# A transformer layer on one core: routing table columns laid side by side, an early silu, ranks between the two transposes, and one written order for the first attention batches

### Which function is being tuned?

```python
def ffn(x):                                   # 64 experts, 6 of them per token, 128 slots each
    scores = softmax(xf @ gate_w.T); _, idx = top_k(scores + gate_b, 6)
    pos = ...                                 # how many earlier choices picked the same expert
    xb = zeros((64, 128, 256)).at[expert, pos].set(xf[token], mode='drop')
    h = silu(einsum(xb, w1)) * einsum(xb, w3); yb = einsum(h, w2)
    y = zeros_like(xf).at[token].add(yb[expert, pos] * weight * (pos < 128))
    return y + (silu(xf @ ws1.T) * (xf @ ws3.T)) @ ws2.T
def attention(x):                             # 16 heads of 16, rotary q and k, k and v from a latent
    p = softmax(where(page(k) <= page(q), q @ k.T / 4, -inf))
    return (p @ v) @ wo
x = x + 0.5 * ffn(layernorm(x))
x = x + attention(layernorm(x))
x = x + 0.5 * ffn(layernorm(x))
```

### What was edited?

In routing, `at_slot` is stored with the 128 slots of one tile and choice side by side, where the 6 choices of one slot were side by side; `slot_no` has no copy for each choice any more, and the ranks are copied in pairs (`rank_twice`) for the comparison. ScalarE runs a one-column silu behind the exponents of each batch. On TensorE, `ranks` goes between the second half of the table and the second transpose. In attention, the steps of batches -2, -1 and 0 (a, b and c below), which three lists with places gave, are given by one written order; the steps are the same.

```diff
@@ -199,14 +199,16 @@
         prod = sb("prod", [P, NT, K, E], BF16)
         half_sum = sb("half_sum", [P, NT * K, E // 2], BF16)
         rank = sb("rank", [P, NT, K], BF16)
-        at_slot = sb("at_slot", [P, NT, CAP, K], F16)
+        rank_twice = sb("rank_twice", [P, NT, K, 2], BF16)
+        at_slot = sb("at_slot", [P, NT, K, CAP], F16)
         who = sb("who", [P, NT, K, E], F16)
-        slot_no = sb("slot_no", [P, CAP, K], BF16)
+        slot_no = sb("slot_no", [P, CAP], BF16)
         silu = [sb(f"silu{n}", [P, T]) for n in range(RING)]
         hidden = [sb(f"hidden{j}", [P, T]) for j in range(3)]
         table = sb("table", [P, E])
         empty = sb("empty", [P, E])
         zero = sb("zero", [P, P], BF16)
+        ahead = sb("ahead", [P, 1])
 
         p_turn = ps("p_turn", [P, T])
         p_gate = ps("p_gate", [P, 2, NT, E])
@@ -331,6 +333,10 @@
                                                    accum_out=gsum[:, t:t + 1])
                     ins.then_inc(exp_ready, 1)
 
+                def silu_ahead():
+
+                    nc.scalar.activation(ahead[:], w.eps[:, 0:1], ACT.Silu)
+
                 def silus(c, j):
 
                     k, n = up_number(c, j)
@@ -365,6 +371,7 @@
 
                 def chunk(c, i, u, left):
                     exponents(c)
+                    silu_ahead()
                     silus(c, 0)
                     if left:
                         normalise(c + 1, *later(i, u, 1))
@@ -385,8 +392,7 @@
                 def set_up():
                     nc.vector.memset(earlier[:], 0.0)
                     nc.vector.memset(zero[:], 0.0)
-                    nc.vector.tensor_scalar(slot_no[:], w.iota_slot[:].unsqueeze(2).to_broadcast([P, CAP, K]),
-                                            -1.0, float(2 * CAP - 1), ALU.mult, ALU.add)
+                    nc.vector.tensor_scalar(slot_no[:], w.iota_slot[:], -1.0, float(2 * CAP - 1), ALU.mult, ALU.add)
                     nc.vector.tensor_copy(expert_no[:], w.iota_expert[:])
                     dve.drain()
                     dve.sem_inc(hidden_ready, RING)
@@ -407,10 +413,13 @@
                 def slots(c):
 
                     wait_count(dve, table_added, c)
+                    by_twos = [P, 2 * K, CAP // 2, 2]
                     for r in range(2):
-                        nc.vector.tensor_tensor(at_slot[:, 2 * r:2 * r + 2, :, :],
-                                                slot_no[:].unsqueeze(1).to_broadcast([P, 2, CAP, K]),
-                                                rank[:, 2 * r:2 * r + 2, :].unsqueeze(2).to_broadcast([P, 2, CAP, K]),
+                        tiles = slice(2 * r, 2 * r + 2)
+                        nc.vector.tensor_tensor(at_slot[:, tiles, :, :].rearrange("p t k (s n) -> p (t k) s n", n=2),
+                                                slot_no[:].rearrange("p (s n) -> p s n", n=2).unsqueeze(1).to_broadcast(by_twos),
+                                                rank_twice[:, tiles, :, :].rearrange("p t k n -> p (t k) n"
+                                                                                     ).unsqueeze(2).to_broadcast(by_twos),
                                                 ALU.is_equal).then_inc(slots_ready, 1)
 
                 def add_shared(c, u, r):
@@ -483,6 +492,8 @@
                     with nc.allow_low_precision(reason="one integer under 256 in each row, exact in bfloat16"):
                         nc.vector.tensor_reduce(rank[:].rearrange("p t k -> p (t k)"), half_sum[:, :, 0:E // 4],
                                                 AX.X, ALU.add)
+                    dve.drain()
+                    nc.vector.tensor_copy(rank_twice[:], rank[:].unsqueeze(3).to_broadcast([P, NT, K, 2]))
                     if left:
                         add_shared(c, u, 0)
                         nc.vector.tensor_reduce(newer[:], picked[:].rearrange("p t e -> p e t"), AX.X, ALU.add)
@@ -547,7 +558,7 @@
                     pe.wait_ge(who_ready, c + 1)
                     for t in (2 * r, 2 * r + 1):
                         for k in range(K):
-                            ins = nc.tensor.matmul(p_table[:, 0:E], at_slot[:, t, :, k], who[:, t, k, :],
+                            ins = nc.tensor.matmul(p_table[:, 0:E], at_slot[:, t, k, :], who[:, t, k, :],
                                                    start=False, stop=True, skip_group_check=True)
                     if r == 1:
                         ins.then_inc(table_added, 1)
@@ -588,13 +599,15 @@
                     up(c, 1)
                     if not left:
                         ranks(c)
-                    for r in range(2):
-                        if c:
-                            add_to_table(c - 1, r)
-                        if left:
-                            turn(c + 1, r)
+                    if c:
+                        add_to_table(c - 1, 0)
+                    if left:
+                        turn(c + 1, 0)
+                    if c:
+                        add_to_table(c - 1, 1)
                     if left:
                         ranks(c)
+                        turn(c + 1, 1)
                     shared(c, 0)
                     if left:
                         up(c + 1, 2)
@@ -970,53 +983,46 @@
...
-FIRST_INPUT = (of_batch(-2, [("XT", 0), ("XT", 1), ("STATS", 0), ("STATS", 1), ("STATS", 2), ("STATS", 3),
-                             ("NORM", 0), ("NORM", 1), ("NORM", 2), ("NORM", 3),
...
-FIRST_SCORES = steps_of(
-    from_to(0.0, 0.36, of_batch(-1, quads_maxima(range(2))))
-    + from_to(0.36, 0.72, of_batch(-1, quads_maxima(range(2, QUADS))))
-    + from_to(0.58, 1.0, of_batch(0, quads_probs(0, 2)))
...
-SECOND_SCORES = place(quads_probs(2, QUADS), VALUES + ENTERING + MAXIMA + [(0.06, ("OUT", 1))])
-SECOND_SCORES = with_stack(1, SECOND_SCORES)
-SECOND_SCORES.insert(SECOND_SCORES.index(("SPLIT", K_TILES[0])) + 1, ("STACK", 0))
-TURNS = ([(b, [step]) for b, step in FIRST_INPUT + FIRST_SCORES]
-         + [(0, SECOND_SCORES)]
+FIRST_ORDER = ("a.XT0 a.XT1 a.Q0 a.LAT0 a.STATS0 a.STATS1 a.STATS2 a.STATS3 a.SWAP0 a.K0 a.SWAP1 a.NORM0 "
+               "a.HIGH0 a.Q1 a.SWAP2 a.NORM1 a.NORM2 a.NORM3 a.HIGH1 a.K1 a.SWAP3 b.STATS0 b.STATS1 a.SPLIT0 "
+               "b.V0 b.XT0 b.STATS2 a.SPLIT1 a.HIGH2 b.S1 b.S1 b.S1 a.HIGH3 b.S1 a.SPLIT2 b.S1 b.S1 b.XT1 "
+               "a.SPLIT3 b.S1 b.S1 b.STATS3 b.S1 b.Q0 b.V1 b.S1 b.SWAP0 b.S1 b.S1 b.S1 b.NORM0 b.S1 b.LAT0 "
+               "b.HIGH0 b.S1 b.S1 b.K0 b.S1 b.NORM1 b.S1 b.S1 b.S1 b.NEG0 b.SWAP1 c.V0 b.S1 c.V1 b.S1 b.SPLIT0 "
+               "b.S1 b.NORM2 b.K1 b.MAX0 b.S1 b.S1 b.S1 b.S1 b.Q1 b.HIGH1 b.S1 b.S1 c.S2 c.S2 b.SWAP2 c.S2 c.S2 "
+               "b.NORM3 c.STATS0 b.SPLIT1 b.S1 b.S1 c.S2 b.SWAP3 c.S2 b.S1 c.PV c.XT0 b.S1 c.S2 c.S2 b.S1 b.S1 "
...
+               "c.S2 c.HIGH3 c.SPLIT2 c.PV c.S1 c.OUT2 c.PV c.S1 c.SPLIT3")
+FIRST_TURNS = {"a": -2, "b": -1, "c": 0}
+
+
+def counted_steps():
+
+    return {"S1": iter(ALL_MAXIMA), "S2": iter([s for s in OUTPUTS if s[0] == "S2"]),
+            "PV": iter([("PV", g, x) for g in range(QUADS) for x in GROUPS])}
+
+
+def first_steps(text):
+
+    counted = {tag: counted_steps() for tag in FIRST_TURNS}
+    steps = []
+    for tag, word in [entry.split(".") for entry in text.split()]:
+        step = next(counted[tag][word]) if word in counted[tag] else (word[:-1], int(word[-1]))
+        steps.append((FIRST_TURNS[tag], step))
+    for b in FIRST_TURNS.values():
+        for half in range(2):
+            behind = [("S2", 2 * half + 1, "C", GROUP_BANKS["C"] - 1), ("SPLIT", K_TILES[half])]
+            at = max(n for n, step in enumerate(steps) if step[0] == b and step[1] in behind)
+            steps.insert(at + 1, (b, ("STACK", half)))
+    return steps
+
+
+TURNS = ([(b, [step]) for b, step in first_steps(FIRST_ORDER)]
          + [(b, FULL_TURN) for b in range(1, B - 3)]
          + [(B - 3, with_stacks(without(IN_ORDER, NEXT_INPUT))),
             (B - 2, without(IN_ORDER, ENTERING)),
```

### What does the profiler show before the change?

One profiled execution on the slowest core, in us unless ns is written; L12 is line 12 of the kernel. 1 busy time (PEld: TensorE's weight loads), 2 busy tenths in 40 slices (PEclk: granted clock), 3 DMA queues, 4 the chain that ended last, 5 costly groups with the idle time before them and its releaser, 6 DMA issues. The chain is left out here.

```text
span 1841.9 us, 32027 instructions
## 1 busy us (share of the span) xinstructions
PE 1746.9 (95%) x10554; PEld 1113.1 (60%) x10554; DVE 1301.5 (71%) x3400; ACT 1080.6 (59%) x2260; POOL 842.8 (46%) x923
## 2 busy tenths in 40 slices
PE   6999999999967789999999999999899999999997
PEld 3666666677753345555555555555466666667775
DVE  5777877566647577777777777776377777766664
ACT  5666666114514668888888888877566666621111
POOL 1111110787754656666666666650011111057776
PEclk9999999999988899999999999999999999999998
DMA  2324332899963324444444344441123343269996
GB/s 94 119 87 141 104 113 75 234 258 262 264 132 92 82 82 105 105 112 111 118 113 105 107 117 120 104 103 56 61 78 121 99 122 123 67 180 263 265 261 137
DMA packets 192302, 243.71 MB, mean 132 GB/s; under 512 B 17575, under 2 KB 159623, under 8 KB 192142
## 3 DMA queue, kind: packets, MB, share of 16 engines
q1 hardware_dynamic: 166030, 202.36, 37.3%
q0 software_dynamic: 24576, 37.77, 10.7%
q10 hardware_dynamic: 1536, 1.58, 0.2%
HBM read 126.65 MB, written 63.86 MB: 103 GB/s over the span
## 5 line engine op out<-in xcount | busy, mean ns | idle before, releaser
L1460 DVE TENSOR_REDUCE a_smax<-a_p_ring 128x1 f32<-128x512 f32 (+2 forms) x768 | 341.6, 504 | 98.9 <-PE a_p_ring L1551 95.9
L1356 ACT ACTIVATE a_probs<-a_p_ring 128x512 f32<-128x512 f32 x640 | 354.7, 611 | 29.2 <-PE a_p_ring L1563 27.1
L54 POOL TENSOR_TENSOR f_rstd<-f_mv,eps 128x4 f32<-128x4 f32 x31 | 14.1, 456 | 503.5 <-DVE f_mv L48 501.2
L1551 PE MATMUL a_p_ring<-p_ks,p_qs 100*128 100x512 bf16 (+3 forms) x1024 | 217.5, 303 | 11.1 <-DVE a_smax L1460 4.8
L694 ACT ACTIVATE e_silu<-e_p_up 128x176 f32<-128x176 f32 x128 | 40.6, 318 | 310.7 <-PE e_p_up L786 310.7
L1563 PE MATMUL a_p_ring<-p_qs,p_ks 103*128 103x512 bf16 (+3 forms) x1024 | 216.2, 304 | 3.7 <-DVE a_smax L1460 1.5
L533 PE MATMUL f_p_up<-f_xnT,ws1T 128*128 128x512 f32 x384 | 184.8, 604 | 0.1
L141 POOL DMA_INDIRECT h_got<-rows,slot_token x128 | 125.7, 982 | 120.6 <-DVE slot_token L504 81.1
L533 PE MATMUL f_p_up<-f_xnT,ws3T 128*128 128x512 f32 x384 | 180.4, 592 | 0.0
L574 PE MATMUL f_p_z<-ws2T,f_hidden 128*128 128x256 f32 (+1 forms) x768 | 179.4, 382 | 1.0 <-DVE f_hidden L404 1.0
L786 PE MATMUL e_p_up<-h_w,e_xT 128*128 128x352 f32 x512 | 175.1, 465 | 0.0
(11 more groups left out here) (173 smaller groups left out, 3549.9 us busy)
## 6 DMA issues: line engine op xcount, KB each, us to landing
h_w<-w_in SPq DMA_DIRECT2D x128, 352.0 KB
p_qs<-a_parts SPq DMA_DIRECT2D x192, 128.0 KB, 2.6
p_ks<-a_parts SPq DMA_DIRECT2D x192, 128.0 KB, 2.5
h_w<-w_in SPq DMA_DIRECT2D x128, 176.0 KB
rows<-first_row SPq DMA_DIRECT2D x16, 640.0 KB, 6.4
rows<-f_row SPq DMA_DIRECT2D x16, 640.0 KB, 6.2
x<-x_in SPq DMA_DIRECT2D x16, 512.0 KB, 5.4
acc<-x SPq DMA_DIRECT2D x16, 512.0 KB, 3.3
```

Source lines behind the costliest of these rows:

```text
L1356: nc.scalar.activation(to[:], p_score[s][:], ACT.Exp, scale=SCALE).then_inc(score_free[s], 1)
L1460: ins = nc.vector.tensor_reduce(smax[:, t, 4 * g + h:4 * g + h + 1], p_score[s][:, at:at + length], AX.X, ALU.max)
L1551: ins = nc.tensor.matmul(p_score[s][:, at:at + length], qs[1 - u][0:SR + MASK, 4 * g + h, t * P:(t + 1) * P], ks[1 - u][0:SR + MASK, 4 * g ...
```

### How fast was the old version?

| | |
|---|---|
| time, median of 3 runs | 1843.89 us (1843.58 to 1845.49) |
| the profiled execution's own time | 1843.73 us |
| its span in the trace | 1841.9 us |
| TensorE matmuls busy | 1746.9 us (95%) |
| VectorE busy | 1301.5 us (71%) |
| ScalarE busy | 1080.6 us (59%) |
| GpSimd busy | 842.8 us (46%) |

### What did the forecast say?

The prediction took TensorE to bound the kernel in routing. From 1843.9 us it subtracted 23 us for routing and 7 us for attention's filling, giving 1814 us, with 1801 to 1828 as the range.

### What happened to the run time?

Faster: a run takes 2.5% less time than it did.

| | before | after |
|---|---|---|
| time, median | 1844.69 us (1843.58 to 1847.73, 4 runs) | 1797.90 us (1794.58 to 1799.79, 4 runs) |
| ratio | | 0.9747 (0.9729 to 0.9764) |
| the profiled execution's own time | 1843.73 us | 1797.56 us |
| its span in the trace | 1841.9 us | 1795.8 us |
| from one batch of routing to the next | 19.17 us | 18.30 us |

The change takes 46.8 us away, 2.5%. The predicted 1814 us with the range 1801 to 1828 had the direction and not the size. The landmarks of the two traces say where the time went: routing is 12.1 us shorter in the first layer and 10.7 us in the second, the filling of attention (its first batches, before the written order repeats) is 22.6 us shorter, and the rest moves by about a microsecond.

A forecast was written before the change was run, and what follows sets the result against it.

The forecast's parts named there:

- The table's spacing: Routing's table matmuls: 59 ns apart against the ranks' 29 ns; if the stationary operand's stride costs it, 0.7 us saved a batch.
- The wait for the emptied bank: Routing, first transpose's end to the second: 0.93 us stay, with the ranks inside; the whole stretch falls from 3.01 to 2.24 us.
- The early silu and the pair copy lie off the path: Routing: ScalarE's one-column silu and the paired copy of the ranks were given no part in the time saved.
- the hidden product as a possible new wait: Routing: hidden ready at 184.46, shared product would start at 184.84, so no new wait should end there.
- Routing's sum: Routing's table and bank terms together: 0.77 us a batch, over 30 batches 23 us.
- I count 7 us: Attention's filling: the new order takes most of the 7.4 us wait for GpSimd and some smaller waits; least certain term.
- The way to the slower side: Table loads stay slow and in-order engines wait some 15 us more in attention's filling: about 1850 us; chance of slower 0.03.

### Why was the prediction right in routing as a sum, and wrong in attention?

**The measured gain** is 46.8 us (1844.7 to 1797.9 us), outside the predicted range because attention gave three times what was counted for it. Half is attention's written order: put into the kernel before alone, it took 22.7 us away, against 7 us forecast. The other half, 23.2 us, is routing: the difference between that kernel and the kernel with everything. The main cause in attention is that the new order starts batch 1's row maxima and batch 2's projections while batch 0's first probabilities are still being computed. With the steps in the new order but without that overlap, the kernel before gained only 8.0 us, and the filling (the 129.8 us from attention's first transpose to the first transpose of its output) took 122.0 us, where the whole new order alone brought it to 105.7.

**The table's spacing: right in its direction, nearly twice too large in its size.** The prediction divided the 0.71 us of a table half by its 12 matmuls, read 59 ns, and put the whole difference to 29 ns down to the stationary operand, whose columns are six elements apart. The stride does cost time: side by side the matmuls are 29 ns apart, and a mean weight load went from 141 to 98 ns with the shape and type unchanged. But before, the matmuls were 45 ns apart, 0.54 us a half; from there to 0.71 TensorE waited for the rows of the first transpose, which ScalarE finished at 183.25 us, 0.06 us ahead of it. So the stride is worth 24 x 0.016 = 0.4 us of TensorE's time a batch and not 0.7, and with the layout alone none of it reached the end: 1845.14 us, ratio 1.0009 (0.9993 to 1.0026). The Trainium skill's page "SBUF — State Buffer", section "Door 1: The DMA port swizzle", says that SBUF lines are 16 bytes and need two or more hits each for full bandwidth, and that a step of up to 8 bf16 elements is free. Six fp16 elements are 12 bytes, mostly one hit a line, so the slower loads agree with the first statement; by the second this step would be free, and here it was not: the measurement decides. No run had another step, so the lines as the cause are not shown. The Trainium skill's page "TensorE: Matmul & The Clock Gate", section "Weight-path perf modes — Fast Weight Load (FWL) and DoubleRow", gives the fast load's read pattern as packed or strided, for 128 columns of weights that are not fp32; both layouts fit that, and here the strided one took 16 ns a matmul more.

**The wait for the emptied bank: right.** The prediction said that the second transpose would still come 0.93 us after the first one's end, when ScalarE has emptied their PSUM bank, and that the ranks would fit inside. They did, and it stayed 0.93 us; with the ranks alone moved, the kernel took 1833.35 us, 10.5 us less. The stretch of a batch from the first table half to the shared product, 3.01 us before, was forecast as 2.24 us and measured as 2.22.

**"The early silu and the pair copy lie off the path": wrong for the silu.** With the early silu taken out of the finished kernel the time rose by 9.2 us, to 1807.05, and a batch from 18.30 to 18.69 us. The rows of the first transpose were late because the 1.28 us load of silu's table started only when the shared product arrived, and the rows stand behind it. They already set the start of the first transpose in the kernel before, and a faster table half only makes the wait for them longer: 0.72 us from the table's start to the transpose with the layout alone, where it had been 0.71. The prediction checked only the hidden product as a possible new wait, and not the rows. The copy in pairs cost nothing that shows: the layout alone, which has the copy too, kept a batch at 19.17 us.

**Routing's sum: right, and in part by luck.** Forecast 0.77 us a batch and 23 us in all; measured 0.87 us a batch and 23.2 us. The 0.36 us that the prediction gave to the faster first table half came only because the early silu, which it gave nothing, was part of the change. The old layout with the early silu and the moved ranks was not run; from the rows its stretch would be about 0.54 + 0.49 + 0.95 + 0.47 = 2.45 us (an estimate), so that the layout and the early silu would share the step from 2.63 to 2.22 about equally. Two misses also offset each other: 0.77 us was too little, and 30 batches too many. Of the 0.87, 0.79 are the stretch, and 0.08 come behind it, where the shared product follows a transpose instead of the ranks (2.60 us to the next step, was 2.68). It is 14 batches a layer that have both a table and a transpose: 14 x 0.87 = 12.2, and the first layer lost 12.1 us. The second lost 10.7, since its first batch took 20.4 us instead of 18.9: the ranks, now ahead of the second transpose, waited there 1.2 us for the picked experts, and the granted clock was 0.91 in the first 19.5 us, where it was 1.00 before.

**"I count 7 us" for the filling of attention: the step that failed.** The prediction took one wait, 7.4 us for GpSimd's maxima, as the size of what an order could give, and had no term for TensorE's clock. That wait did go, to 0.4 us, but the filling fell by 22.6 us. 13.0 us of that are TensorE's idle time (26.6 to 13.5), and 9.6 us are busy time: the same 536 matmuls took 103.2 us at a mean granted clock of 0.85, and 93.7 us at 0.91. Of the idle time 7.0 us are GpSimd's and 6.0 us the other waits together, so the term had GpSimd's and lacked the others and all of the clock. The clock fell behind idle stretches: in the old order it was 1.00 from 595 to 600 us, where TensorE idled 1.9 us, 0.53 in the next 5 us, where it idled 3.0, and 0.50, the lower of its two levels (1.2 GHz), in the 5 us behind those; in the new order it was 1.00 from 570 us to the filling's end at 647. Whether it would have stayed up with the idle time alone filled was not tried. The better sign stood in the windows before: VectorE, with 87 us of work in the filling the next load after TensorE's 103, did only 2.3 us of it in one stretch of 15 us. In the new order it did 13.1 us in the 15 us at that place, and TensorE was busy all of them.

**The way to the slower side** needed the table's loads to stay slow and the new order to wait more in the filling. Neither came.

### What carries over to other kernels?

Where a queue of work is shortened, look at every input of the next step, not at the one wait that the profile names: the table's 24 faster matmuls gained nothing as long as the rows behind them came late. The layout alone was worth nothing and the moved ranks alone 10.5 us; both together were worth 14.1 us (1821.14 to 1807.05), though a batch is as long as with the ranks alone (18.69 and 18.71 us), and with the early silu 23.2 us. So an edit that measures nothing alone is not yet useless. A group's duration divided by its count is not the spacing: the last matmul's own time and a wait behind it can hide in it. For a pipeline's filling, compare each engine's busy time with the stage's length in short windows; an engine that is nearly idle in one window and full in the next shows what another order can give, and TensorE's busy time at a lower clock is part of the price.

### What did the runs show of the hardware?

The stationary operand's stride shows in the spacing of small matmuls: 45 ns with a step of 12 bytes, 29 ns side by side, both with 64 moving fp16 columns; the mean weight load took 141 and 98 ns.

A table load of ScalarE took 1.28 us, and the next function started 0.02 us behind it (189.73 + 1.28 = 191.01, start 191.03), with the instruction before ending at 189.71. The Trainium skill's page "ScalarE: Activation LUTs", section "What ACT_TABLE_LOAD costs", gives 1283 ns for the load, as here, and about 1380 ns of drain beside it; no such drain is seen in this trace.

The granted clock in attention's filling read 0.50 (from 605 to 610 us before) or 1.00 (from 595 to 600), its two levels of 1.2 and 2.4 GHz, or a mixture of both in a window. With the old order the mean was 0.85, with the new one 0.91 to 0.92, and in the two orders without the overlap 0.85 again.
